# One place in the rotation of PSUM banks moved, double buffers for layer 1's attention sums, and another order of the preparation

## The diff under test

Three things are changed. In the list of units `unused` goes from behind `nt` to behind `norm`, so that `k01`, `lq`, `k23` and `nt` each take the bank after the one they had; every other unit keeps its bank. `o1_sb`, `o_hl`, `o_t` and the inverse sums have two buffers, taken by the parity of the graph, and the waits on them go one graph further back. The preparation has another order on all engines: the scale of q has a transpose and a matmul of its own (`top_q`), ScalarE splits the map weights before it sums the squares of the q weights, the splits of the q and k weights come in another order, and the lower parts of layer 1's weights are made in slots 1 and 2 in place of slot 1 alone.

```diff
@@ -64,7 +64,7 @@
 B_MAX = 1 << 20
 UNITS = (
     (("s1a", -4), ("s1b", -4), ("m01", 2), ("m23", 2), ("wo", -5), ("va", 2), ("lv", -4), ("vb", 3)),
-    (("q01", 1), ("o1e", -5), ("q23", 1), ("o1o", -4), ("norm", 1), ("k01", 1), ("lq", -3), ("k23", 1), ("nt", 1), ("unused", B_MAX),
+    (("q01", 1), ("o1e", -5), ("q23", 1), ("o1o", -4), ("norm", 1), ("unused", B_MAX), ("k01", 1), ("lq", -3), ("k23", 1), ("nt", 1),
      ("lk", -3), ("wo", -5)),
 )
 BANKS = 4
...
@@ -286,9 +286,9 @@
         p1_sb = sb("p1_sb", [P, 2, H1, P])
         p1_hl = sb("p1_hl", [P, 2, 2, H1, P], F16)
         p1_t = sb("p1_t", [P, 2, 2, H1, P], F16)
-        o1_sb = sb("o1_sb", [P, INNER])
-        o_hl = sb("o_hl", [P, 2, INNER], F16)
-        o_t = sb("o_t", [P, 2, C1, P], F16)
+        o1_sb = sb("o1_sb", [P, 2, INNER])
+        o_hl = sb("o_hl", [P, 2, 2, INNER], F16)
+        o_t = sb("o_t", [P, 2, 2, C1, P], F16)
 
         stats0 = sb("stats0", [P, 2, 6])
         mv0 = sb("mv0", [P, 2, 2])
...
@@ -311,7 +311,7 @@
         inv_den = sb("inv_den", [P, H])
         lmx = sb("lmx", [P, 2, H1])
         neg_lmx = sb("neg_lmx", [P, 2, H1])
-        inv_lsum = sb("inv_lsum", [P, H1])
+        inv_lsum = sb("inv_lsum", [P, 2, H1])
 
 
         s_ps = ctx.enter_context(nc.psum_tensor("s_ps", [P, 2, 4, P], F32))
...
@@ -429,10 +429,10 @@
 
 
         PREP = ([("turn_m", c) for c in range(C)] + [("turn_gcn", 0), ("top_m", 0), ("top_m", 1)]
-                + [("make_v", c) for c in range(3)] + [("top_v", 0), ("top_v", 1), ("make_v", 3), ("bias_v", 0)]
-                + [("turn_q", c) for c in range(C)] + [("top_k", 0), ("top_k", 1)] + [("turn_k", c) for c in range(C)]
+                + [("make_v", c) for c in range(3)] + [("top_v", 0), ("top_v", 1), ("top_q", 0), ("top_q", 1), ("make_v", 3), ("bias_v", 0)]
+                + [("turn_q", c) for c in range(3)] + [("top_k", 0), ("turn_q", 3), ("top_k", 1)] + [("turn_k", c) for c in range(C)]
                 + [("top_l", 0), ("top_l", 1)])
-        SMALL = ("turn_gcn", "top_m", "top_v", "bias_v", "top_k", "top_l")
+        SMALL = ("turn_gcn", "top_m", "top_v", "top_q", "bias_v", "top_k", "top_l")
         STAGED = ("make_v", "turn_q", "turn_k")
         ONES = 14
 
...
@@ -481,11 +482,12 @@
                 if s.has(-5):
                     sp.wait_ge(o1_lo, s.at(lambda t: t - 5 + 1))
                     settle(sp, settled_sp, s.i)
-                    if s.has(-6):
-                        sp.wait_ge(unit_full, s.unit("wo", back=1).full)
+                    if s.has(-7):
+                        sp.wait_ge(unit_full, s.unit("wo", back=2).full)
                     settle(sp, settled_sp, s.i)
-                    sp.dma_start_transpose(o_t[:, :, :, :].rearrange("p s c n -> p (s c) n"),
-                                           o_hl[:, :, :].rearrange("p s n -> p (s n)")).then_inc(o1_in, 16)
+                    b = (s.n - 5) % 2
+                    sp.dma_start_transpose(o_t[:, b].rearrange("p s c n -> p (s c) n"),
+                                           o_hl[:, b].rearrange("p s n -> p (s n)")).then_inc(o1_in[b], 16)
 
             def turn_h1(s):
                 if s.has(-2):
...
@@ -678,7 +680,8 @@
             def o1_lower(s, behind):
                 if s.has(-behind):
                     pool.wait_ge(o1_hi, s.at(lambda t: t - behind + 1))
-                    nc.gpsimd.tensor_tensor(o_hl[:, 1, :], o1_sb[:, :], o_hl[:, 0, :], ALU.subtract).then_inc(o1_lo, 1)
+                    b = (s.n - behind) % 2
+                    nc.gpsimd.tensor_tensor(o_hl[:, b, 1, :], o1_sb[:, b, :], o_hl[:, b, 0, :], ALU.subtract).then_inc(o1_lo, 1)
 
             def p1_lower(s, behind):
                 if s.has(-behind):
...
@@ -946,8 +949,9 @@
                 if s.has(-behind):
                     u = s.unit("o1e" if behind == 5 else "o1o")
                     act.wait_ge(unit_out[u.bank], u.before + 1)
-                    wait(act, o1_in, s.at(lambda t: 16 * (t - behind)))
-                    nc.scalar.activation(o_hl[:, 0, :], o1_sb[:, :], ACT.Copy).then_inc(o1_hi, 1)
+                    b = (s.n - behind) % 2
+                    wait(act, o1_in[b], s.at(lambda t: 16 * ((t - behind) // 2)))
+                    nc.scalar.activation(o_hl[:, b, 0, :], o1_sb[:, b, :], ACT.Copy).then_inc(o1_hi, 1)
 
             def qk_upper(s, name, src, dst, half, done):
                 if s.has(1):
...
@@ -1001,11 +1005,11 @@
                     scores_exp(s)
                     l1_exp(s, 4)
                     e_upper(s)
-                    if s.n == 0:
-                        l1_weights_upper()
                     m_upper(s)
                     l1_exp(s, 3)
                     squares(s)
+                    if s.n == 0:
+                        l1_weights_upper()
                     v_upper(s, "va", 2)
                     lv_upper(s)
                     h1_rows(s)
...
@@ -1028,34 +1032,41 @@
                     nc.scalar.activation(lw[0][:, :, :], src, ACT.Copy, scale=scale[:, k:k + 1]).then_inc(lw_hi, 1)
 
             early, before_0 = Slot(-2, None, B), Slot(-1, None, B)
-            x_rows(Slot(-3, None, B))
+            act.wait_ge(ln0_step, 4)
+            for a in range(2):
+                act.wait_ge(x_in[a], 16)
+                nc.scalar.activation(xa[:, a, :], xa[:, a, :], ACT.Relu, bias=shift0[:, a:a + 1],
+                                     scale=rstd0[:, a:a + 1]).then_inc(h_done, 1)
+                act.wait_ge(h_done, a + 1)
+                nc.scalar.activation(h_hl[:, a, 0, :], xa[:, a, :], ACT.Copy).then_inc(h_hi, 1)
+            for c in range(C):
+                split_upper("turn_m", w_m, c, M, 1)
             for c in range(C):
                 act.wait_ge(q_in[c], 16)
             squares_of(st_q, QW, w_q[0][:, :, :])
-            for c in range(C):
-                split_upper("turn_m", w_m, c, M, 1)
-            for c in range(C):
+            for c in range(3):
                 split_upper("make_v", w_v, c, V, 2)
-            m_upper(early)
-            squares(early)
             act.wait_ge(k_in, 16)
             squares_of(st_k, KW, w_k[0][:, :, :])
+            m_upper(early)
+            split_upper("make_v", w_v, 3, V, 2)
+            squares(early)
             act.wait_ge(square_sum, 1)
-            for c in range(3):
+            for c in range(C):
                 split_upper("turn_q", w_q, c, Q, 3)
             x_rows(before_0)
-            split_upper("turn_q", w_q, 3, Q, 3)
-            v_upper(early, "va", 2)
-            v_upper(early, "vb", 3)
+            act.wait_ge(square_sum, 2)
+            for c in range(3):
+                split_upper("turn_k", w_k, c, K, 4)
             qk_upper(before_0, "q", q_sb, q_hl, 0, q_hi)
-            qk_upper(before_0, "q", q_sb, q_hl, 1, q_hi)
-            act.wait_ge(square_sum, 2)
-            for c in range(C):
-                split_upper("turn_k", w_k, c, K, 4)
+            split_upper("turn_k", w_k, 3, K, 4)
             act.wait_ge(l_in, 16 * len(st_l))
             for n, (src, _, lw, _) in enumerate(st_l):
                 squares_of(src, L_FIRST + n, lw[0][:, :, :])
             act.wait_ge(square_sum, 2 + len(st_l))
+            qk_upper(before_0, "q", q_sb, q_hl, 1, q_hi)
+            v_upper(early, "va", 2)
+            v_upper(early, "vb", 3)
             qk_upper(before_0, "k", k_sb, k_hl, 0, k_hi)
             qk_upper(before_0, "k", k_sb, k_hl, 1, k_hi)
             act.wait_ge(ones_in, ONES)
...
@@ -1217,13 +1228,14 @@
                 if s.has(-behind):
                     u = s.unit("o1e" if behind == 5 else "o1o")
                     dve.wait_ge(unit_full, u.full)
-                    wait(dve, o1_lo, s.at(lambda t: t - behind))
+                    wait(dve, o1_lo, s.at(lambda t: t - behind - 1))
                     o1 = unit_ps[:, u.bank, 0:H1 * (DH + 1)].rearrange("p (h d) -> p h d", h=H1)
-                    nc.vector.reciprocal(inv_lsum[:, :], o1[:, :, DH]).then_inc(inv_lsum_done, 1)
+                    inverse = inv_lsum[:, (s.n - behind) % 2, :]
+                    nc.vector.reciprocal(inverse, o1[:, :, DH]).then_inc(inv_lsum_done, 1)
                     dve.wait_ge(inv_lsum_done, s.at(lambda t: t - behind + 1))
                     nc.vector.tensor_tensor(
-                        o1_sb[:, :].rearrange("p (h d) -> p h d", h=H1), o1[:, :, 0:DH],
-                        inv_lsum[:, :].unsqueeze(2).broadcast_to([P, H1, DH]), ALU.mult).then_inc(unit_out[u.bank], 1)
+                        o1_sb[:, (s.n - behind) % 2, :].rearrange("p (h d) -> p h d", h=H1), o1[:, :, 0:DH],
+                        inverse.unsqueeze(2).broadcast_to([P, H1, DH]), ALU.mult).then_inc(unit_out[u.bank], 1)
 
             def norm_sums(s):
                 if s.has(1):
...
@@ -1603,14 +1622,14 @@
                     _, out, before, _ = prep_at(kind, c)
                     pe.wait_ge(out, before + 1)
 
-            def top_of(kind, first, n, k, ready, count):
-
-                ps = start_prep(kind, 0)
```

(115 more changed lines are left out.)

## The program it belongs to

```python
# layer 0: 8 heads of 64
h = relu(layernorm(x))
m = h @ map_w.T + map_b
n = m_heads / max(norm(m_heads), 1e-8)
cos_adj = (n @ n.T masked) > 0.1
q = m @ q_w.T + q_b;  k = m @ k_w.T + k_b
p = softmax(where(adj, NEG, q @ k.T / 8)) * keep
A = cos_adj * p
sem_h = h @ gcn_map_w.T + gcn_map_b
x = x + relu((A @ sem_h @ gcn_W.T) / (A.sum(-1) + 1))
# layer 1: 4 heads of 64
h = relu(layernorm(x))
q, k, v = h @ Wq, h @ Wk, h @ Wv
x = x + (softmax(where(adj, q @ k.T / 8, -inf)) @ v) @ Wo + bo
```

## The kernel as it stood

| | |
|---|---|
| time, median of 3 runs | 2659.5 us |
| profiled execution | 2660.15 us, span 2658.3 us |
| granted TensorE clock, whole span | 0.985 |
| busy share of the span: PE, DVE, ACT, POOL | 95%, 77%, 63%, 79% |
| PE busy in 115 to 2540 us | 2349.63 of 2425 us, clock 1.00 |
| DVE, ACT, POOL busy there | 1907.86, 1563.48, 1985.05 us |
| DMA engines busy there, mean | 0.58 |

### Profiler output for the unedited kernel

One profiled execution on the slowest core, in us unless ns is written; L12 is line 12 of the kernel. 1 busy time (PEld: TensorE's weight loads), 2 busy tenths in 40 slices (PEclk: granted clock), 3 DMA queues, 4 the chain that ended last, 5 costly groups with the idle time before them and its releaser, 6 DMA issues.

```text
span 2658.3 us, 78340 instructions
## 1 busy us (share of the span) xinstructions
PE 2515.4 (95%) x30437; PEld 2004.2 (75%) x30437; DVE 2045.1 (77%) x3477; ACT 1672.5 (63%) x4449; POOL 2093.5 (79%) x2391
## 2 busy tenths in 40 slices
PE   6799999999999999999999999999999999999996
PEld 4677777777777777787777777777777777777774
DVE  4777877877877877877877877877877877877874
ACT  4466666666666666666666666666666666666654
POOL 3578788788788788788788788788878778778773
PEclk8899999999999999999999999999999999999997
DMA  5256555556556556556565555555656555556544
GB/s 144 53 105 119 108 117 117 109 113 122 109 112 123 109 113 122 109 118 119 107 117 120 107 117 120 107 118 119 110 115 119 110 115 119 110 115 120 110 90 96
DMA packets 830705, 299.04 MB, mean 112 GB/s; under 512 B 772608, under 2 KB 780288, under 8 KB 830336
## 3 DMA queue, kind: packets, MB, share of 16 engines
q1 hardware_dynamic: 830336, 294.04, 55.6%
HBM read 75.80 MB, written 33.55 MB: 41 GB/s over the span
## 4 chain that ended last, share of the span: by engine, by line
POOL 28%; PE 25%; ACT 12%; DVE 12%; DMA 9%; issue 8%; SPq 6%; ACTq 0%; DVEq 0%; POOLq 0%
PE unit_ps L1646 10%; DMA o_t<-o_hl 8%; PE unit_ps L1654 7%; ACT e_ec L868 7%; POOL p_hl L687 4%; POOL h_hl L706 4%; POOL e_ec L692 4%; PE unit_ps L1774 4%; DVE qk_hl L1174 4%; POOL sq_t L735 4%; SPq L550 3%; SPq L559 3%; DVE mx L1108 2%; DVE e_ec L1101 2%; POOL h_hl L669 2%
## 5 line engine op out<-in xcount | busy, mean ns | idle before, releaser
L868 ACT ACTIVATE e_ec<-e_ec,neg_mx 128x128 f32<-128x128 f32 x1016 | 393.0, 388 | 4.2
L1774 PE MATMUL unit_ps<-m_hl,w_q_hi 128*128 128x256 f16 x2048 | 359.0, 274 | 1.9 <-POOL m_hl L758 1.9
L1774 PE MATMUL unit_ps<-m_hl,w_k_hi 128*128 128x256 f16 x2048 | 358.9, 274 | 1.3 <-DVE w_k_lo L1473 1.3
L1646 PE MATMUL unit_ps<-h_t,w_m_hi 128*128 128x256 f16 x2048 | 341.0, 274 | 6.0 <-DVE w_m_lo L1473 6.0
L1654 PE MATMUL unit_ps<-w_v_hi,h_t 128*128 128x512 f16 x1024 | 325.1, 379 | 0.8 <-DVE w_v_lo L1473 0.8
L687 POOL TENSOR_TENSOR p_hl<-p_sb,p_hl 128x512 f16<-128x512 f32 x128 | 148.4, 1159 | 186.4 <-ACT p_hl L889 186.4
L1174 DVE TENSOR_TENSOR qk_hl<-qk_sb,qk_hl 128x512 f16<-128x512 f32 x128 | 147.3, 1151 | 187.7 <-ACT qk_hl L958 187.7
L692 POOL TENSOR_TENSOR e_ec<-e_ec 128x1024 f16<-128x1024 f32 x126 | 270.1, 2144 | 21.7 <-ACT e_ec L896 21.7
L1646 PE MATMUL unit_ps<-h_t,w_m_lo 128*128 128x256 f16 x1024 | 279.7, 273 | 0.0
L669 POOL TENSOR_TENSOR h_hl<-h_sb,h_hl 128x512 f16<-128x512 f32 x128 | 148.5, 1160 | 154.4 <-ACT h_hl L931 154.4
L958 ACT ACTIVATE qk_hl<-qk_sb 128x512 f16<-128x512 f32 x256 | 152.5, 619 | 180.8 <-DVE qk_sb L1150 180.8
(11 more groups left out here) (225 smaller groups left out, 7655.5 us busy)
## 6 DMA issues: line engine op xcount, KB each, us to landing
xa<-in_x_dram SPq DMA_DIRECT2D x128, 256.0 KB, 3.6
xres<-in_x_dram SPq DMA_DIRECT2D x128, 256.0 KB, 2.8
out_dram<-ybuf SPq DMA_DIRECT2D x128, 256.0 KB, 2.4
h_t<-h_hl SPq DMA_TRANSPOSE x256, 3.2
ec_t<-e_ec SPq DMA_TRANSPOSE x254, 3.2
adj_in<-in_adj_dram SPq DMA_DIRECT2D x128, 16.0 KB, 2.0
p_t<-p_hl SPq DMA_TRANSPOSE x128, 3.2
o_t<-o_hl SPq DMA_TRANSPOSE x128, 3.2
```

Source lines behind the costliest of these rows:

```text
L868: ins = nc.scalar.activation(e[:, h, :], e[:, h, :], ACT.Exp, bias=neg[:, h:h + 1], scale=SCALE, accum_out=sums[:, h:h + 1])
L1646: ins = nc.tensor.matmul(out, w[a][:, i, c * P:(c + 1) * P], h[:, :, b, i, :], start=n == 0, stop=n == len(passes) - 1)
L1774: ins = nc.tensor.matmul(ps[:, c % 2 * 2 * P:(c % 2 + 1) * 2 * P], w[a][:, i, c * P:(c + 1) * P], parts[:, b, i, :], start=n == 0, stop=n ...
```

## Forecast, written ahead of the run

The prediction took TensorE to set the time in the slots, idle about 75 of 2425 us. It summed 2659.5 - 74 (`lk` wait) + 4 (new waits) - 4 (preparation) = 2585.5 us, range 2570 to 2618.

## On the chip

Run time went down by 4.4%.

The change takes the kernel from 2659.07 us to 2542.59 us (2542.2 to 2543.33, 4 runs): ratio 0.9563, 95% interval 0.9546 to 0.958, 116.5 us less.

The account below looks back on a forecast made before the run.

Parts of the forecast that it names:

- The wait of layer 1's k product goes: In the slots: TensorE's wait for the eviction of `lq`, 74.2 us in some 62 pairs of slots, all goes.
- The change takes away both causes: In the slots: `lk` now follows `k01`, evicted early, and two buffers let ScalarE copy without its wait; 74 us go.
- ScalarE's idle time is not the limit: In the slots: ScalarE's 274 us of waiting for the turn of the sums are not added to the gain.
- "74 us" for the slots: In the slots: TensorE's whole idle time at the `lk` product, about 1.2 us per pair, counted as gain.
- 4 us come back as new waits: In the slots: some 4 us of small new waits, as GpSimd and the scores, exponentials and turns get less slack.
- The feared wait of layer 0's k behind the eviction of q: In the slots: `k01` waits for `q23`'s eviction, say 1.4 us per pair, giving 2672 us; slower had chance 0.03.
- "4 us" for the preparation: In the preparation: shorter waits gain 4 us, not 11, since later steps are chained anew.
- the two waits that it named: In the preparation: 6.0 us for lower parts of the map weights shrink; 5.3 us for a peak is filled.
- The drain was put at nothing: After the last scores, at the kernel's end: the prediction's sum has no term for it.

## Afterwards

### Why the prediction was right in direction and wrong in size

**The main cause.** The gain in the slots comes from the second buffer for the split sums. With one buffer ScalarE stood 4.3 us in every odd slot (274.2 us in 64 waits) until the turn of the sums before had landed, and its copies of k and of layer 1's q behind it came late. VectorE's subtraction for k then started while GpSimd ran one of 2.13 us, and stood until 0.55 us after that one's end (in 56 of 57 waits), so that TensorE waited for the eviction of layer 1's q behind it. With that one buffer doubled and nothing else changed the kernel took 2571.2 us where the kernel before took 2654.5 us in the same set of runs, and two slots took 38.44 us in place of 39.84. With the bank place moved and nothing else it took 2642.0 against 2657.7 us.

**"The wait of layer 1's k product goes": right.** TensorE's 74.2 us of waiting there for the eviction of layer 1's q are 0.0 after. They are 57 waits, not one in each of some 62 pairs.

**"The change takes away both causes": half right.** The prediction named the bank and ScalarE's hold as causes and didn't ask what each is worth. They are links of one chain. Without the hold, the bank causes no wait: with the sums' buffers doubled alone the kernel took 2567.5 us, with the bank place moved as well 2566.7 us. With the hold left and the bank place moved, other waits came: 34.9 us at the scores and 17.4 us at layer 1's scores, where the kernel before had 5.1 and 1.9 us. The sentence that ScalarE's idle time is not the limit was right in not adding 274 us and wrong in its reason: the moment at which ScalarE is let go did set the loop. With nothing doubled and only the turn issued ahead of 1.15 us of load issues, the kernel took 2582.3 against 2654.5 us, and the product waited 9 times in place of 57. The chain of waits of the page said so beforehand: 25% TensorE and 8% in the turn of the sums, in a kernel whose TensorE was busy 95% of the span. The Trainium skill, "Perfetto Trace Analysis", section "Optimization Strategy", says that a gap that repeats on the engine that should be saturated can mean that SBUF or PSUM is short for the next tile. The trace agrees, with 57 gaps of 1.3 us in the mean: what was short was not the PSUM bank that TensorE waited for but the SBUF buffer of the split sums, ahead of ScalarE.

**"74 us" for the slots: too small; they gave 88.3 us.** The term added up idle time, and a gap costs more than it is written with, since the last matmul ahead of it is shown to its end. At the gap that is written as 1.24 us, the second of two 128-column products starts at 1342.78 us and is shown for 0.22 us, while its predecessor was followed after 0.06 us. Without the gap layer 1's k product would have started near 1342.84 us and not at 1344.24, which is 1.40 us; and two slots took 39.86 us with this wait and 38.45 us without it. Reckoned so, from start to start, the 57 waits cost 83.5 us; the other 4.8 us of the 88.3 aren't traced to single waits.

**"4 us come back as new waits": wrong, none did.** TensorE is busy 500.00 of 500 us in the slots after, and its waits there other than the one taken away are 9.8 us, where they were 11.0. GpSimd's busy share rose from 79% to 83% and did not limit. The feared wait of layer 0's k behind the eviction of q didn't come: it is 0.4 us in the whole kernel.

**"4 us" for the preparation: the step that failed most; it gave 20.7 us,** and 20.1 us with the new order alone. The prediction took 4 of the 11 us in the two waits that it named, because later steps would be chained anew, and left out the clock. TensorE's waits for a peak and for the lower parts of the map weights were 8.4 and 6.0 us before; in the 56 us ahead of the first scores of after they are

```profile
PE s_ps L1632 <- DVE peak L1364: 1.5, 2, 1.1
PE unit_ps L1665 <- DVE w_m_lo L1487: 0.7, 1, 0.7
```

and the waits for the lower parts of the value, q and k weights, 6.6 us before, are 1.1 us; the one new wait of size is 2.8 us, for a largest value. So later waits went too and did not take the gain back. Windows of before, up to the first scores (us; PE, PEld, DVE, ACT, POOL busy; granted clock; DMA share; GB/s):

```profile
0.00:76.00 76.00, 46.83 (x295) 35.54 (x295) 36.33 (x90) 29.79 (x45) 23.31 (x49) 0.84 0.46 126
```

and of after:

```profile
0.00:56.00 56.00, 39.71 (x304) 31.36 (x306) 35.85 (x92) 29.68 (x45) 24.20 (x49) 0.94 0.64 171
```

TensorE's idle time falls by 12.9 us (76 less 46.83 against 56 less 39.71), and its busy time by 7.1 us for about the same instructions. The busy time goes with the granted clock of the stretch, 0.94 and not 0.84; the first k products, before and after, show it:

```profile
L1774 PE MATMUL unit_ps<-m_hl,w_k_hi 128*128 128x256 f16 x32 | 8.6, 360 | 1.3 <-DVE w_k_lo L1473 1.3
L1794 PE MATMUL unit_ps<-m_hl,w_k_hi 128*128 128x256 f16 x32 | 5.5, 273 | 0.4 <-DVE qk_sb L1161 0.4
```

So the shorter idle stretches paid twice. All six kernels with the old order have a clock of 0.82 to 0.87 and a busy time of 44.7 to 48.1 us there, the two with the new order 0.94 and 0.96, and 39.7 and 41.9 us, so the gain belongs to the order, though its 7.1 us are known only to within some us.

**The drain was put at nothing, without a reason; it took 8.2 us less.** TensorE's waits in it changed little (5.6 us for the last turned attention weights and 4.9 us for a turned h in both kernels, 8.5 and 6.0 us for the turned sums), but in the last 38 us the granted clock was 0.72 before and 0.87 after. Over all kernels of this study the drain takes 68.3 to 76.5 us. The kernels with both the second buffers and the new bank place have the shortest ones, 68.3 and 69.1 us, and the one with only the split sums doubled has 74.7 us. Whether the change makes this difference or the clock that happens to be granted there stays open.

These sizes, 14 us in the slots and 4 us of waits that stayed away, 17 us in the preparation and 8 us in the drain, are together the 43 us by which the prediction of 2585.5 us was too high. With any one of them foreseen, the measured 2542.6 us would still have lain below the range.

### What to carry to other kernels

When the engine that is busy 95% of the time holds only a quarter of the chain that ended last, as here, look for a loop through the other engines: follow the chain up from the wait to the place where an engine stands still in front of ready work, and give that place its buffer. Moving the wait's own resource mostly moved the wait here, 15.7 us against 83 us from the buffer. Price a wait that repeats by how much the period would shrink (start to start) and not by its idle time, and price a shorter preparation by the clock as well as by the waits. If a buffer isn't to be had, look at what the DMA queue issues ahead of the transfer that the loop hangs on: here two lines in another order gave 72 us of the time. And don't expect the wait to shrink by what you moved: list it slot by slot, as a mean can hide slots with all of it and slots with none, and look at what the other engines run where the two kinds part.

### What the runs showed of the hardware that was not expected

VectorE's subtraction of 128x512 elements and GpSimd's of 128x1024 hold each other up. In the slot at 1182.66 us of the kernel before, VectorE's started just ahead of GpSimd's and took 0.69 us, and GpSimd's took 2.61 us and not 2.13; where both started at 824.01 us, VectorE's took 2.68 us and ended 0.55 us after GpSimd's. All 58 of VectorE's subtractions for q and k that started together with one of GpSimd's or during it ended 0.54 to 0.55 us after it.

The turn of the sums (128x512 float16) stood 4.97 us on the chain of waits in one slot of the kernel before and 3.23 us in one slot of the kernel with the bank place alone, while its slice on the queue of before was 1.20 us long; what makes the difference wasn't tried. Where TensorE had gaps of some us between its products, the granted clock was below full speed in the mean, so part of the stretch ran at 1.2 GHz and not at 2.4: 0.84 in the preparation and 0.72 in the last 38 us before, 0.94 and 0.87 after. The last two products with Wo began with a matmul shown for 0.61 us before and for 0.39 us after.
